# Batch 1's second gate product and residual products, moved in pieces between the first score units of batch 0

## The chip, the cores and the metric

The kernel runs on one core of one Trainium2 chip. The metric is the time of one execution on the device in microseconds (us). Engines are named as in the profile: PE is TensorE's matmuls, PEld its weight loads, DVE VectorE, ACT ScalarE, POOL GpSimd, and SP the engine that issues most transfers.

## The reference

Eight batches of 256 rows with 512 features pass through two layers, each with an attention part and a feed-forward part. All data are fp32.

```python
x = x + tanh(g_xattn[0]) * L0_xattn(layernorm(x), ctx)   # retention with decay masks, gate relu(x @ wg), product with wo
x = x + tanh(g_ffn[0])   * L0_ffn(layernorm(x))          # relu MLP plus an expert matrix times summed softmax weights
x = x + tanh(g_xattn[1]) * L1_xattn(layernorm(x), ctx)   # 8 heads of 32 rows, softmax over 512 features
x = x + tanh(g_ffn[1])   * L1_ffn(layernorm(x))          # shared MLP plus top-6 of 64 experts
```

What matters here stands in the first and the third line. In the first, with O the retention output:

```python
Y = (O - mean) / sqrt(var + 1e-3) * gamma + beta
W = relu(x @ wg_w)
return W * Y @ wo_w
```

In the third the scores of a head are `q.T @ k` over its 32 rows, 512 by 512, then a softmax and a product with the context.

## The kernel before

The program has three parts, one after the other on every engine. The first, `setup_and_scores`, runs over the batches once and leaves the mask sums A in `AT`, and values and normed rows in DRAM. The second, `main_loop`, takes each of the eight batches through the first layer (units `F.*`), the attention of the second layer (`T.*`, for the last batch `L.*`) and the routing of the last part (`R.*`). The third, `experts`, computes the 64 experts in pairs and adds up the outputs. All weights but the experts' stay in SBUF.

In `main_loop` the order of work is written out by hand. `ORDER` and `ENDING` are lists of units, each with a lag in batches; `schedule()` (L482) unrolls them, and edits the start by hand: units named in `early` are put behind a unit given as key, and those in `moved` are taken out of their old place. Every engine walks through the same list in `steps` (L553) and does its own share of a unit, so the list orders all engines, and an engine that has no share passes over the unit.

In the first round batch 0 has the machine nearly alone, and batch 1's first-layer units are used to fill it. The units of this case are, with their lines:

- `T.S0` to `T.S7` (scores, L1364): PE computes 4 heads of 32 rows against 512 columns, 4 matmuls side by side in the array, into the four banks of `quad`. DVE then takes the row maxima (L1057, `t_nmx<-banks`) over 2048 columns. There is one `quad`, so the next `T.S` waits for the maxima of the one before it.
- `T.P0` (L1074 to L1078, five small operations on DVE) splits the first four maxima into bf16 parts; `T.M0` (L1413) transposes them on PE, and ACT copies them to a row.
- `T.Q0`, `T.Q1`, ... (L1426, L1429): PE computes the scores once more, turned and shifted by the maxima, into the same `quad`; it waits until `quad` is free, and ACT takes exponentials from it (L857).
- `T.V0` (L1444): the product of the exponentials with the context.
- `F.gateA`, `F.gateB` (L1276): the two halves of `x @ wg`, 8 matmuls of 256 columns each; DVE multiplies each half with the normed retention output into `f_zT` (L976).
- `F.x1a`, `F.x1b` (L1266, `banks<-wo,f_zT`): the product with `wo` for rows 0 to 127 and 128 to 255, 4 matmuls of 512 columns each; DVE adds the residual into `f_xs` (L985).
- `F.stats2`, `F.norm2` (DVE, with a power on POOL), `F.turn2A`, `F.turn2B` (L1258): the next layer norm and its transposes.
- `F.next` (SP, L662 to L668): loads values, normed rows and x of the next batch, each after the last reader of its buffer.

An fp32 matmul leaves two records in the trace, so a unit of 4 matmuls is x8 in the rows. Three banks (`work`) go round among the other products; `occupants()` (L499) gives every unit that needs one the next bank in the order of the schedule, and the semaphore count at which the bank's last user has been read. The order of the schedule thus also sets who waits for whose bank. Where a product needs data of the other engines it waits with a count, as here for the residual product:

```python
if ready and k % 2 == 0:
    pe.wait_ge(ready, first + k // 2)
```

Of the kernel before, what the change touches and what calls it, by code (L numbers as in the profile page):

```python
# [14 lines left out]
P = 128  # L15
NB, S, D = 8, 256, 512
T = S // P
NT = NB * T
KC = D // P
# [3 lines left out]
G = 4  # L23
# [458 lines left out]
def schedule():  # L482

    units = [(name, s - lag) for s in range(STEPS) for name, lag in ORDER if 0 <= s - lag < NB]
    units[units.index(("F.gateA", 0))] = ("G.gateA", 0)
    units[units.index(("F.gateB", 0))] = ("G.gateB", 0)
    units.insert(units.index(("F.out1", 0)) + 1, ("G.second", 0))
    early = {("F.x1b", 0): (("G.out0", 1), ("G.out1", 1)), ("F.weight", 0): (("F.stats", 1), ("F.norm", 1)),
             ("F.norm3", 0): (("F.turnA", 1), ("F.turnB", 1), ("F.gateA", 1))}
    moved = [(f"F.{n}", 1) for n in ("out0", "out1", "stats", "norm", "turnA", "turnB", "gateA")]  # L490
    units = [u for unit in units if unit not in moved for u in (unit, *early.get(unit, ()))]
    return [("G.first", 0)] + units + ENDING


SCHEDULE = schedule()


# [56 lines left out]
def steps(stages):  # L554

    assert set(stages) <= {name for name, _ in SCHEDULE}
    for name, b in SCHEDULE:
        if name in stages:
            stages[name](b)


def main_loop(nc, io, outer, mid, v):
# [5 lines left out]
    wg, wo, wupT, wdnT, wmix, wg1, wsu, wsd = (v[n] for n in "wg wo wupT wdnT wmix wg1 wsu wsd".split())  # L568
# [13 lines left out]
    xnT = put("b_xnT", [P, KC, S], 85)  # L582
    xin = put("b_x", [P, T, D], 89)
    norm = put("f_norm", [P, T, D], 93)
    normT = put("f_normT", [P, KC, S], 97)
    hT = put("f_hT", [P, KC, S], 101)
    zT = put("f_zT", [P, KC, S], 105)
# [43 lines left out]
    def bank(name, b):  # L631
        return work[WORK[name, b][0]]
# [6 lines left out]
    W = {}  # L639
# [32 lines left out]
    def sync(sp):  # L672
# [37 lines left out]
        def shared_rows(b):  # L710
            sp.wait_ge(W["x1_ok"], 2 * NB)
            sp.wait_ge(W["nr_kept"], 16 * (UPS[-2] + 1))
            for k, c in enumerate(UPS[:-1]):
                sp.dma_start(nrT[k][:, :, :], nrT_d[c, :, :].rearrange("p (k s) -> p k s", k=KC)).then_inc(W["nr_in"], 16)

        steps({"F.keys": f_keys, "F.down1": loads_ahead, "T.cT": t_values, "F.next": f_next, "R.acc": r_acc, "R.keep": r_keep, "L.load": shared_rows})
        sp.wait_ge(W["pv_mm"], 8 * NB)
        sp.wait_ge(W["accst0"], 16 * 3)
# [3 lines left out]
    def gpsimd(pool):  # L722
# [70 lines left out]
        def last_rows(t, first, end):  # L793
            def stage(b):
# [3 lines left out]
            return stage  # L798

        steps({"R.stats": r_rsqrt, "F.stats": f_rsqrt(1), "F.stats2": f_rsqrt(2), "F.stats3": f_rsqrt(3),  # L800
               "T.add0": add(0), "T.add1": add(1), "T.sum0a": sum_up(0, 1), "T.sum0b": sum_up(0, 2), "T.sum0c": sum_up(0, 3),
               "T.sum1a": sum_up(1, 1), "T.sum1b": sum_up(1, 2), "T.sum1c": sum_up(1, 3),
# [4 lines left out]
    def scalar(act):  # L807
# [124 lines left out]
        for c in range(len(UPS)):  # L932
            stages[f"L.up{c}" if c else "L.up0d"] = shared_raw(c)
        steps(stages)
        assert not fills

# [299 lines left out]
    def tensor(pe):  # L1236
        mm, tr = nc.tensor.matmul, nc.tensor.transpose

        def open_bank(name, b):

            k, before = WORK[name, b]
            if before:
                pe.wait_ge(W[before[0]], before[1])
            return work[k]

        def open_quad(name, b):

            if QUAD[name, b]:
                s, n = QUAD[name, b]
                pe.wait_ge(W[s], n)  # L1250
# [18 lines left out]
        def by_features(dst, w, rhs, half, ready=None, first=0):  # L1269

            for j in range(2):
                o = 2 * half + j
                for k in range(KC):
                    if ready and j == 0 and k % 2 == 0:
                        pe.wait_ge(ready, first + k // 2)
                    ins = mm(dst[:, j * S:(j + 1) * S], w[:, k, o * P:(o + 1) * P], rhs[:, k, :], start=(k == 0), stop=(k == KC - 1))  # L1276
            return ins
# [22 lines left out]
        def f_gate(half):  # L1300
# [3 lines left out]
                by_features(open_bank(f"F.gate{'AB'[half]}", b), wg, xnT, half).then_inc(W["gate_mm"], 1)  # L1304
            return stage

        def first_gate(b):
            pe.wait_ge(W["xnT_in"], 16)
            pe.wait_ge(v["gate_in"], 16 * 3)
            by_features(quad[:, G - 1, :], wg, xnT, 0).then_inc(W["gate_mm"], 1)  # L1310
# [57 lines left out]
        def last_scores(name):  # L1368
            i, n, qs, halved = PIECES[name]
            g, m = n // KC, n % KC  # L1370

            def stage(b):
                if n in (0, KC):
                    pe.wait_ge(W["q_ok"], 2 * b + g + 1)
                if i == 0:
                    pe.wait_ge(W[f"key_in{b % 2}"], 16 * (b // 2 + 1))
                if name == "L.S1a":
                    for s, count in WORK[name, b]:
                        pe.wait_ge(W[s], count)
                open_quad(name, b)  # L1380
                dst = pair_b if halved else quad
                for q in range(qs.start, qs.stop):
                    r = slice(q * HD, (q + 1) * HD)
                    ins = mm(dst[:, q - qs.start, :], qry[b % 2][r, g, m * P:(m + 1) * P], key[b % 2][r, g, :], start=True, stop=True)
                ins.then_inc(W["s_mm"], 1)
            return stage
# [21 lines left out]
        def rows_of(g):  # L1408
            def stage(b):
                pe.wait_ge(W["nmp_ok"], 2 * b + g + 1)  # L1410
                dst = open_bank(f"{'TL'[b == LB]}.M{g}", b)[:, :].bitcast(BF16)
                for m in range(KC):
                    ins = tr(dst[:, m * P:(m + 1) * P], nmp[:, m, :, :].rearrange("p h k -> p (h k)"), ident16[:, :])  # L1413
                ins.then_inc(W["mT_mm"], 1)
            return stage
# [32 lines left out]
        def sums(g):  # L1448
            def stage(b):
                dst = open_bank(f"T.Z{g}", b)  # L1450
                pe.wait_ge(W["sum_ok"], 3 * (2 * b + g) + 3)
                for q in range(G):
                    ins = mm(dst[q * HD:(q + 1) * HD, :], ones32[:, :], psum0[:, q, :], start=True, stop=True)
                ins.then_inc(W["z_mm"], 1)
            return stage
# [61 lines left out]
        def r_pos(b):  # L1517
            pe.wait_ge(W["m_ok"], b + 1)
            dst = open_bank("R.pos", b)
            for t in range(T):  # L1520
                mm(dst[:, t * E1:(t + 1) * E1], before16[:, :], chosen16[:, t, :], start=True, stop=False)
                if t == 1:
                    mm(dst[:, t * E1:(t + 1) * E1], ones16[:, :], chosen16[:, 0, :], start=False, stop=False)
                ins = mm(dst[:, t * E1:(t + 1) * E1], ones16[:, :], cum16[b % 2][:, :], start=False, stop=True)
            ins.then_inc(W["pos_mm"], 1)

        stages = {"G.first": first_gate, "G.second": second_gate, "F.mix": f_mix, "T.M0": rows_of(0), "T.M1": rows_of(1), "T.Z0": sums(0), "T.Z1": sums(1),
                  "R.gates": r_gates, "R.pos": r_pos, "L.M0": rows_of(0), "L.M1": rows_of(1)}
        for t in range(T):
# [21 lines left out]
            stages[f"T.V{n}"] = weighted(n)  # L1551
        for name in PIECES:
            stages[name] = last_scores(name)
        steps(stages)

    v.update(W=W, quad=quad, work=work, pV=pV, xg=xg, eo=eo, xT=xT, e_acc=e_acc, diag=diag, shT=shT, raw=raw)
    return dict(sync=sync, gpsimd=gpsimd, scalar=scalar, vector=vector, tensor=tensor)


# [425 lines left out]
```

## Time and profile before

| | |
|---|---|
| median of 3 runs | 1055.82 us |
| lowest, highest | 1053.34 us, 1057.88 us |
| the profiled execution | 1054.74 us |
| its span, first to last instruction | 1053.0 us |
| PE busy | 993.8 us (94%) |
| PEld busy | 606.8 us (58%) |
| DVE busy | 603.7 us (57%) |
| POOL busy | 465.5 us (44%) |
| ACT busy | 335.0 us (32%) |
| mean granted clock of PE | 0.987 |

The profile is of one execution. A clock of 1.00 is 2.4 GHz, 0.50 is 1.2 GHz. Busy time of PE counts pipelined matmuls, so it says that something was under way, not at what rate; and the same matmul is longer at the lower clock. Idle time of an engine costs something only where the chain that ended last passes through it.

### The profile page before, as it was taken

How to read it: one execution, taken by the hardware profiler on the slowest of the kernel's cores; microseconds unless marked ns; L12 is line 12 of the kernel's file. 1: busy time of each engine (PE TensorE's matmuls, PEld its weight loads, DVE VectorE, ACT ScalarE, POOL GpSimd, SP SyncE). 2: the span in 40 equal slices, each digit the busy share in tenths (PEclk: the TensorE clock that was granted, in tenths of full speed). 3: DMA queues.
4: the chain of work that ended last, by engine and by line, in shares of the span. 5: the costliest groups of instructions: out<-in, count | busy, mean ns of one | idle time of the engine just before them, and what ended most of it. 6: DMA issues, size and time to landing. Idle time of an engine off the chain costs nothing.

```text
span 1053.0 us, 15353 instructions
## 1 busy us (share of the span) xinstructions
PE 993.8 (94%) x5629; PEld 606.8 (58%) x5630; DVE 603.7 (57%) x1249; ACT 335.0 (32%) x491; POOL 465.5 (44%) x457
## 2 busy tenths in 40 slices
PE   7999899999999999999999998895999999999887
PEld 6986445554554564564464462344777777776432
DVE  3334454675765765855846756743655556553566
ACT  3411023323224133233223332442434444443221
POOL 1000023724756657567577553462355555556000
PEclk9999899999999999999999999997999999999999
DMA  8893268598682581590530327556899999965998
GB/s 316 292 390 115 83 221 333 206 346 329 222 303 100 190 309 45 193 350 1 188 116 32 103 80 305 204 210 253 300 370 383 376 370 372 372 250 214 376 417 324
DMA packets 93622, 262.23 MB, mean 249 GB/s; under 512 B 10454, under 2 KB 10582, under 8 KB 92784
## 3 DMA queue, kind: packets, MB, share of 16 engines
q1 hardware_dynamic: 43760, 146.18, 38.0%
q10 hardware_dynamic: 31872, 63.97, 16.2%
q0 software_dynamic: 17920, 51.15, 12.4%
q8 instruction: 44, 0.72, 0.3%
q14 instruction: 26, 0.21, 0.1%
HBM read 129.91 MB, written 139.72 MB: 256 GB/s over the span
## 4 chain that ended last, share of the span: by engine, by line
PE 71%; DVE 7%; POOL 7%; DMA 7%; issue 4%; ACT 3%; SPq 0%; POOLq 0%; ACTq 0%; DVEq 0%
PE banks L1266 17%; PE banks L1861 11%; PE banks L1276 10%; PE banks L1850 6%; DMA e_eo<-y_d 6%; PE banks L1870 6%; POOL t_psum L766 5%; PE banks L1364 5%; PE banks L1426 5%; PE banks L1444 2%; DVE t_nmx L1057 2%; ACT t_probs L857 2%; PE banks L396 1%; PE banks L402 1%; PE banks L407 1%
## 5 line engine op out<-in xcount | busy, mean ns | idle before, releaser
L1684 POOL DMA_INDIRECT y_d<-e_eo,e_ids x128 | 124.5, 972 | 126.7 <-DVE e_eo L1781 94.0
L1057 DVE TENSOR_REDUCE t_nmx<-banks 128x4 f32<-128x2048 f32 x56 | 128.1, 2288 | 61.2 <-PE banks L1364 61.2
L766 POOL TENSOR_TENSOR t_psum<-t_psum,t_probs 128x512 f32<-128x512 f32 x104 | 128.5, 1267 | 63.4 <-ACT t_probs L857 62.6
L857 ACT ACTIVATE t_probs<-banks 128x2048 f32<-128x2048 f32 x56 | 105.2, 1878 | 141.0 <-PE banks L1429 117.1
L778 POOL DMA_INDIRECT xs_d<-r_norm,r_xaddr x96 | 96.4, 1004 | 46.5 <-issue 24.9
L736 POOL TENSOR_TENSOR f_rstd<-f_veps,mhalf 128x2 f32<-128x2 f32 x24 | 16.8, 699 | 149.0 <-DVE f_veps L955 149.0
L1426 PE MATMUL banks<-b_qry,b_key 32*128 32x512 f32 x512 | 73.0, 639 | 7.8 <-ACT t_probs L857 5.7
L1850 PEld LDWEIGHTS banks<-ident,e_xg 128*128 128x128 f32 x512 | 57.4, 144 | 32.6 <-issue 32.5
L1850 PE MATMUL banks<-ident,e_xg 128*128 128x128 f32 x512 | 64.4, 281 | 10.9 <-DMA e_xg<-xs_d 10.9
L766 POOL TENSOR_TENSOR t_psum<-t_probs,t_probs 128x512 f32<-128x512 f32 x52 | 66.5, 1315 | 12.1 <-DVE b_qry L1047 6.0
L1364 PE MATMUL banks<-b_key,b_qry 32*128 32x512 f32 x448 | 65.0, 650 | 7.0 <-DVE t_nmx L1057 5.3
L1775 DVE TENSOR_TENSOR e_hT<-banks,e_gate 64x256 f32<-64x256 f32 x64 | 27.0, 422 | 67.2 <-ACT e_gate L1698 67.2
L1266 PE MATMUL banks<-wmix,f_normT 128*128 128x256 f32 (+1 forms) x256 | 60.4, 388 | 0.3 <-ACT f_normT L826 0.3
L1276 PE MATMUL banks<-b_xnT,wg 128*128 128x256 f32 x256 | 60.4, 390 | 0.1
L1266 PE MATMUL banks<-wo,f_zT 128*128 128x512 f32 x128 | 58.6, 601 | 1.6 <-DVE f_zT L976 1.6
L1276 PE MATMUL banks<-f_normT,wupT 128*128 128x256 f32 x256 | 59.2, 385 | 0.0
L1266 PE MATMUL banks<-wdnT,f_hT 128*128 128x512 f32 x128 | 58.8, 604 | 0.0
L1276 PEld LDWEIGHTS banks<-b_xnT,wg 128*128 128x128 f32 x256 | 48.3, 193 | 16.8 <-issue 10.5
L1276 PEld LDWEIGHTS banks<-f_normT,wupT 128*128 128x128 f32 x256 | 47.5, 190 | 16.4 <-issue 10.5
L1266 PEld LDWEIGHTS banks<-wmix,f_normT 128*128 128x128 f32 x256 | 47.4, 190 | 16.3 <-issue 9.7
L1698 ACT ACTIVATE e_gate<-banks 64x256 f32<-64x256 f32 x64 | 24.2, 378 | 91.8 <-PE banks L1861 91.8
L1444 PE MATMUL banks<-t_probs,b_cT 128*32 128x512 f32 x416 | 52.0, 603 | 0.3 <-ACT t_probs L857 0.3
(223 smaller groups left out, 1633.0 us busy)
## 6 DMA issues: line engine op xcount, KB each, us to landing
xs_d<-zero ACTq DMA_DIRECT2D x32, 1056.0 KB, 6.7
e_xg<-xs_d SPq DMA_DIRECT2D x32, 1056.0 KB, 16.6
y_d<-zero ACTq DMA_DIRECT2D x24, 1024.0 KB, 7.6
e_xg<-y_d SPq DMA_DIRECT2D x16, 768.0 KB, 14.7
e_eo<-y_d SPq DMA_DIRECT2D x16, 768.0 KB, 14.4
wo<-in_wud SPq DMA_DIRECT2D x6, 768.0 KB, 12.5
wupT<-in_wud SPq DMA_DIRECT2D x6, 768.0 KB, 12.3
a_x<-in_x SPq DMA_DIRECT2D x8, 512.0 KB, 4.6
```

The costliest lines, as they stand in the source:

```text
L766: ins = g_.tensor_tensor(psum0[:, q, :], first[:, q, :], probs[s % NP][:, q, :], ALU.add)
L778: g_.indirect_dma_start(out=xs_d, out_offset=bass.IndirectOffsetOnAxis(ap=xaddr[b % 2][:, t, k:k + 1], axis=0), in_=normR[b % 2][:, t, :], ...
L857: A(probs[s % NP][:, :, :], quad[:, :, :], ACT.Exp, scale=SCALE1).then_inc(W["exp_ok"], 1)
L1057: V.tensor_reduce(nmx[g][:, m, :], quad[:, :, :], axis=AX.X, op=ALU.max, negate=True).then_inc(W["mx_ok"], 1)
L1266: ins = mm(dst, lhs[:, k, t * P:(t + 1) * P], w[:, k, :], start=(k == 0), stop=(k == KC - 1))
L1276: ins = mm(dst[:, j * S:(j + 1) * S], w[:, k, o * P:(o + 1) * P], rhs[:, k, :], start=(k == 0), stop=(k == KC - 1))
L1364: ins = mm(quad[:, q, :], qry[b % 2][r, g, m * P:(m + 1) * P], key[b % 2][r, g, :], start=True, stop=True)
L1426: mm(quad[:, q, :], key[b % 2][r, g, n * P:(n + 1) * P], qry[b % 2][r, g, :], start=True, stop=False)
L1444: ins = mm(pV[q * HD:(q + 1) * HD, :], cT[:, n, r:r + HD], probs[s % NP][:, q, :], start=(n == 0), stop=(n == KC - 1))
L1684: g_.indirect_dma_start(out=y_d, out_offset=bass.IndirectOffsetOnAxis(ap=ids[:, HC * p + n:HC * p + n + 1], axis=0), in_=eo[u][:, n, :], i ...
L1850: last = tr(dst[:, k * P:(k + 1) * P], xg[u][:, HT * e + t, k * P:(k + 1) * P], ident[:, :])
L1861: last = mm(pU[e][:, 0:CAP], wu[u][:, e, k, :], xT[p % 3][:, e, k, :], start=(k == 0), stop=(k == KC - 1))
```

## The change

The second gate product of batch 1 is split by output chunk into `G.gate0` (4 matmuls, behind `T.S0` of batch 0) and `G.gate1` (4, behind `T.S1`). `F.x1a` of batch 1 comes behind `T.S2`. `F.x1b` of batch 1 is split over its contraction into `G.x1b0` (2 matmuls, behind `T.S3`) and `G.x1b1` (2, behind `T.M0`). The units `F.gateB` and `F.x1b` of batch 1 stay in the list for DVE and for the plan of banks, and do nothing on PE. The arithmetic is the same, with the same number of matmuls.

```diff
--- before.py
+++ after.py
@@ -486,8 +486,10 @@
     units[units.index(("F.gateB", 0))] = ("G.gateB", 0)
     units.insert(units.index(("F.out1", 0)) + 1, ("G.second", 0))
     early = {("F.x1b", 0): (("G.out0", 1), ("G.out1", 1)), ("F.weight", 0): (("F.stats", 1), ("F.norm", 1)),
-             ("F.norm3", 0): (("F.turnA", 1), ("F.turnB", 1), ("F.gateA", 1))}
-    moved = [(f"F.{n}", 1) for n in ("out0", "out1", "stats", "norm", "turnA", "turnB", "gateA")]
+             ("F.norm3", 0): (("F.turnA", 1), ("F.turnB", 1), ("F.gateA", 1)),
+             ("T.S0", 0): (("G.gate0", 1),), ("T.S1", 0): (("G.gate1", 1), ("F.gateB", 1)), ("T.S2", 0): (("F.x1a", 1),),
+             ("T.S3", 0): (("G.x1b0", 1),), ("T.S4", 0): (("F.x1b", 1),), ("T.M0", 0): (("G.x1b1", 1),)}
+    moved = [(f"F.{n}", 1) for n in ("out0", "out1", "stats", "norm", "turnA", "turnB", "gateA", "gateB", "x1a", "x1b")]
     units = [u for unit in units if unit not in moved for u in (unit, *early.get(unit, ()))]
     return [("G.first", 0)] + units + ENDING
 
@@ -557,6 +559,11 @@
     for name, b in SCHEDULE:
         if name in stages:
             stages[name](b)
+
+
+def unless(skipped, stage):
+
+    return lambda b: None if b == skipped else stage(b)
 
 
 def main_loop(nc, io, outer, mid, v):
@@ -1304,6 +1311,26 @@
                 by_features(open_bank(f"F.gate{'AB'[half]}", b), wg, xnT, half).then_inc(W["gate_mm"], 1)
             return stage
 
+        def gate_part(j):
+            def stage(b):
+                dst = open_bank("F.gateB", b) if j == 0 else bank("F.gateB", b)
+                o = 2 + j
+                for k in range(KC):
+                    ins = mm(dst[:, j * S:(j + 1) * S], wg[:, k, o * P:(o + 1) * P], xnT[:, k, :], start=(k == 0), stop=(k == KC - 1))
+                if j == 1:
+                    ins.then_inc(W["gate_mm"], 1)
+            return stage
+
+        def x1_part(j):
+            def stage(b):
+                dst = open_bank("F.x1b", b) if j == 0 else bank("F.x1b", b)
+                pe.wait_ge(W["zT_ok"], 2 * b + 1 + j)
+                for k in range(2 * j, 2 * j + 2):
+                    ins = mm(dst[:, :], zT[:, k, P:2 * P], wo[:, k, :], start=(k == 0), stop=(k == KC - 1))
+                if j == 1:
+                    ins.then_inc(W["x1_mm"], 1)
+            return stage
+
         def first_gate(b):
             pe.wait_ge(W["xnT_in"], 16)
             pe.wait_ge(v["gate_in"], 16 * 3)
@@ -1551,6 +1578,10 @@
             stages[f"T.V{n}"] = weighted(n)
         for name in PIECES:
             stages[name] = last_scores(name)
+        for j in range(2):
+            stages[f"G.gate{j}"], stages[f"G.x1b{j}"] = gate_part(j), x1_part(j)
+        for name in ("F.gateB", "F.x1b"):
+            stages[name] = unless(1, stages[name])
         steps(stages)
 
     v.update(W=W, quad=quad, work=work, pV=pV, xg=xg, eo=eo, xT=xT, e_acc=e_acc, diag=diag, shT=shT, raw=raw)
```

On PE, the place is the start of batch 0's second-layer attention. `b_key,b_qry` are score units, `b_xnT,wg` gate products, `wo,f_zT` residual products, `ident,t_nmp` is `T.M0` and `b_qry,b_key` is `T.Q0`. Before:

```order
L1364 MATMUL banks<-b_key_69,b_qry_71 128x512 x12
L1276 MATMUL banks<-b_xnT,wg 128x256 x8
L1364 MATMUL banks<-b_key_69,b_qry_71 128x512 x4
L1266 MATMUL banks<-wo,f_zT 128x512 x4
L1364 MATMUL banks<-b_key_69,b_qry_71 128x512 x4
L1413 MATMUL banks<-ident,t_nmp 128x128 x4
L1266 MATMUL banks<-wo,f_zT 128x512 x4
L1426 MATMUL banks<-b_qry_71,b_key_69 128x512 x4
```

With the change, where lines are 7 to 27 higher and the pieces have the lines 1319 and 1329:

```order
L1391 MATMUL banks<-b_key_69,b_qry_71 128x512 x4
L1319 MATMUL banks<-b_xnT,wg 128x256 x4
L1391 MATMUL banks<-b_key_69,b_qry_71 128x512 x4
L1319 MATMUL banks<-b_xnT,wg 128x256 x4
L1391 MATMUL banks<-b_key_69,b_qry_71 128x512 x4
L1273 MATMUL banks<-wo,f_zT 128x512 x4
L1391 MATMUL banks<-b_key_69,b_qry_71 128x512 x4
L1329 MATMUL banks<-wo,f_zT 128x512 x2
L1391 MATMUL banks<-b_key_69,b_qry_71 128x512 x4
L1440 MATMUL banks<-ident,t_nmp 128x128 x4
L1329 MATMUL banks<-wo,f_zT 128x512 x2
L1453 MATMUL banks<-b_qry_71,b_key_69 128x512 x4
```

The three score units that stood in one block are now each followed by 4 matmuls of another product, and `T.S3` by 2; the last 2 stand between `T.M0` and `T.Q0`.

On DVE, in the same place, with the semaphores waited for: `t_nmx` are the maxima, `f_zT` the gate's product, `f_xs_74` the residual of batch 1. Before:

```order
L976 SCALAR_TENSOR_TENSOR f_zT<-banks,f_hT 128x512 [waits b_gate_mm,b_yT_ok]
L1057 TENSOR_REDUCE t_nmx<-banks 128x4 [waits b_s_mm] x3
L976 SCALAR_TENSOR_TENSOR f_zT<-banks,f_hT 128x512 [waits b_gate_mm,b_yT_ok]
L1057 TENSOR_REDUCE t_nmx<-banks 128x4 [waits b_s_mm]
L1074 CAST t_nmp<-t_nmx 128x16 [waits b_zero_ok,b_mx_ok]
L1075 TENSOR_TENSOR t_nmr<-t_nmx,t_nmp 128x16 [waits b_t_chain]
L1076 CAST t_nmp<-t_nmr 128x16 [waits b_t_chain]
L1077 TENSOR_TENSOR t_nmr<-t_nmr,t_nmp 128x16 [waits b_t_chain]
L1078 CAST t_nmp<-t_nmr 128x16 [waits b_t_chain]
L985 SCALAR_TENSOR_TENSOR f_xs_74<-banks,tg_x,b_x 128x512 [waits b_x_in,b_x1_mm]
L1057 TENSOR_REDUCE t_nmx<-banks 128x4 [waits b_s_mm]
L985 SCALAR_TENSOR_TENSOR f_xs_74<-banks,tg_x,b_x 128x512 [waits b_x1_mm]
```

With the change:

```order
L983 SCALAR_TENSOR_TENSOR f_zT<-banks,f_hT 128x512 [waits b_gate_mm,b_yT_ok]
L1064 TENSOR_REDUCE t_nmx<-banks 128x4 [waits b_s_mm] x2
L983 SCALAR_TENSOR_TENSOR f_zT<-banks,f_hT 128x512 [waits b_gate_mm,b_yT_ok]
L1064 TENSOR_REDUCE t_nmx<-banks 128x4 [waits b_s_mm]
L992 SCALAR_TENSOR_TENSOR f_xs_74<-banks,tg_x,b_x 128x512 [waits b_x_in,b_x1_mm]
L1064 TENSOR_REDUCE t_nmx<-banks 128x4 [waits b_s_mm]
L1081 CAST t_nmp<-t_nmx 128x16 [waits b_zero_ok,b_mx_ok]
L1082 TENSOR_TENSOR t_nmr<-t_nmx,t_nmp 128x16 [waits b_t_chain]
L1083 CAST t_nmp<-t_nmr 128x16 [waits b_t_chain]
L1084 TENSOR_TENSOR t_nmr<-t_nmr,t_nmp 128x16 [waits b_t_chain]
L1085 CAST t_nmp<-t_nmr 128x16 [waits b_t_chain]
L1064 TENSOR_REDUCE t_nmx<-banks 128x4 [waits b_s_mm]
```

The second `f_zT` moves from behind the third maxima to behind the second (the second residual follows the last row), and the first residual from behind the five operations of `T.P0` to ahead of the fourth maxima.

In the plan of banks, four units of this stretch change: `T.M0` of batch 0 and `F.x1b` of batch 1 change places between the third and the first bank, `F.turn2B` of batch 1 waits for `x1_ok` 4 in place of `mrow_ok` 1, and `F.mix` of batch 1 for `mrow_ok` 1 in place of `x1_ok` 4. No later unit gets another bank or another count. POOL's and SP's order is the same as before.

## Rows read from the trace of the kernel before

**Rows 1.** Waits of PE: line waiting, what ended it, total us, times, longest.
```profile
PE banks L1850 <- DMA e_xg<-xs_d: 10.9, 1, 10.9
...
PE banks L1364 <- DVE t_nmx L1057: 5.3, 3, 2.4
```

**Rows 2.** Stretch 300:400: stretch, length, busy us by engine (count), PEclk, DMA share, GB/s.
```profile
300.00:400.00 100.00, 98.87 (x596) 57.71 (x596) 61.30 (x133) 30.50 (x36) 64.30 (x58) 1.00 0.63 228
```

**Rows 3.** Chain that ended last, 115 to 170 us: start, length, line or line waited for.
```profile
115.74 0.87 PE banks L1258 x8
...
120.37 1.11 PE banks L1364 x8
...
121.50 2.30 DVE t_nmx L1057
...
123.85 1.19 PE banks L1364 x8
...
125.06 2.30 DVE t_nmx L1057
...
127.41 2.09 PE banks L1364 x8
129.50 4.82 PE banks L1276 x16
134.32 1.07 PE banks L1364 x8
135.39 3.63 PE banks L1266 x8
...
140.09 0.33 PE banks L1413 x4
140.42 3.49 PE banks L1266 x8
143.91 1.07 PE banks L1426 x8
...
147.17 1.14 PE banks L1426 x8
...
148.53 1.48 PE banks L1444 x8
150.01 1.90 PE banks L1258 x8
151.91 1.28 PE banks L1364 x8
...
157.91 3.65 PE banks L1276 x16
```

**Rows 4.** The same view as rows 2, four stretches around the change.
```profile
123.85:127.40 3.55, 1.14 (x8) 0.31 (x8) 2.29 (x1) 0.00 (x0) 0.00 (x0) 0.66 0.00 0
127.40:129.50 2.10, 2.09 (x9) 0.59 (x9) 0.00 (x0) 0.00 (x0) 0.00 (x0) 0.50 0.03 8
129.50:134.30 4.80, 4.80 (x20) 3.79 (x20) 2.29 (x1) 0.00 (x0) 0.00 (x0) 0.76 0.00 0
147.10:152.00 4.90, 4.83 (x32) 2.32 (x33) 1.00 (x2) 2.55 (x4) 1.55 (x3) 0.68 0.96 360
```

**Rows 5.** DVE in order of time: start, us busy, line, operation, tiles, [idle before].
```profile
134.43 0.69 DVE L976 SCALAR_TENSOR_TENSOR f_zT<-banks,f_hT 128x512 f32<-128x512 f32 x1 [2.58 <-PE banks L1276]
...
137.78 0.20 DVE L1074 CAST t_nmp<-t_nmx 128x16 bf16<-128x16 f32 x1
...
138.70 0.20 DVE L1078 CAST t_nmp<-t_nmr 128x16 bf16<-128x16 f32 x1
139.06 0.75 DVE L985 SCALAR_TENSOR_TENSOR f_xs<-banks,tg_x,b_x 128x512 f32<-128x512 f32 x1 [0.16 <-PE banks L1266]
...
147.31 1.00 DVE L999 TENSOR_SCALAR f_norm<-f_xs,f_mv,f_rstd 128x512 f32<-128x512 f32 x2 [0.80 <-POOL f_rstd L736]
```

**Rows 6.** Transfers issued by SP: start, us to issue, line, tiles.
```profile
89.86 0.38 SPq L668 DMA_DIRECT2D b_x<-in_x  x1
```

## The prediction

> **What bounds the kernel now.** I read the waits of PE first, then busy time by stretch, then the chain that ended last. The first two say that PE sets the pace: between 300 and 400 us it is busy 98.87 of 100 us at clock 1.00 [rows 2], and over the whole run its longest wait is 10.9 us for the experts' first transfer, while its waits for score maxima sum to 5.3 us in 3 [rows 1]. The chain shows where two of these lie [rows 3]: `T.S0` of batch 0 runs at 120.37, the maxima take DVE 2.30, `T.S1` follows at 123.85, the maxima 2.30 again, and `T.S2` starts at 127.41. There PE has no other work between the units, since `quad` is full and the next product in its order is behind `T.S2`. From then on every maximum is covered by a product: `F.gateB` at 129.50, `F.x1a` at 135.39, `F.x1b` at 140.42.
>
> These waits cost twice. The granted clock is 0.66 in 123.85 to 127.40, 0.50 in 127.40 to 129.50 and 0.76 in 129.50 to 134.30 [rows 4]: it fell to 1.2 GHz after PE had waited 2.4 us, worked 1.1 and waited again. `T.S2` took 2.09 where `T.S3` took 1.07, and `F.gateB` 4.82 where a product of the same shape takes 3.65 at full clock (the one at 157.91) [rows 3]. That is 1.02 + 1.17 = **2.2 us** lost to the clock.
>
> **The change, step by step.** Matmuls, bytes and weights are the same, so all of it is in when things run between the start of `T.S0` (120.37) and the start of `T.Q0` (143.91), 23.54 us [rows 3]. I rebuild this stretch.
>
> A score unit whose successor waits only for the maxima costs, from start to start, 1.11 on PE, 0.02 until DVE starts, 2.30 on DVE and 0.04 until PE starts: 3.48, which is also 123.85 less 120.37 [rows 3]. What else PE does in it is free up to 3.48 - 1.07 = 2.41.
>
> - `T.S0`, then half of the gate product: 4 matmuls, 3.65 / 2 = 1.83. Less than 2.41, so hidden, and the link is 3.48. PE still waits 0.58.
> - `T.S1`, then the other half, the same: 3.48.
> - `T.S2`, then `F.x1a` in full: 1.07 + 3.63 = 4.70, more than 3.48, so PE goes on without a wait.
> - `T.S3`, then 2 of 4 matmuls of `F.x1b`: 3.49 / 2 = 1.75, hidden: 3.48.
> - `T.S4`, `T.M0` (0.33) and the other 2 (1.75): 2.08, hidden: 3.48.
>
> The sum is 4 x 3.48 + 4.70 = 18.62 in place of 23.54: **4.9 us** less. Of these 2.2 are the clock, and 2.7 are waits: two of 2.41 go, and 0.58 + 0.58 + 0.66 + 0.33 = 2.15 are left or new.
>
> DVE gets two operations moved, each waiting, with maxima queued behind it. The second `f_zT` (0.69) now stands between the second and third maxima and waits for the second half of the gate product, which ends 1.83 after `T.S1`, ahead of the maxima's end; it then runs beside `T.S2`'s 1.07, cover 0.38. Were the cover gone, `T.S3` would still have the 1.24 by which `F.x1a` outlasts its maxima. The first residual (0.75) stands ahead of the fourth maxima [rows 5]. It waits for `F.x1a`, ends 0.16 + 0.75 after it, and `T.S3` takes 1.11 then, so 0.2 is left. It needs batch 1's x, issued at 89.86 [rows 6]. The five operations of `T.P0` run from 137.78 to 138.90, 1.12 [rows 5], between the fourth and fifth maxima, where `T.S4` gives 0.04 + 1.11 of cover: nothing to spare, so `T.M0` may start 0.1 late, inside the 0.33 that PE has there, and the fifth maxima with it. I take 0 for all, with 0.3 against it at most.
>
> The banks: `F.x1b` needs `zT_ok` 3 and `T.M0` `zT_ok` 4, both from `f_zT`, done some 7 us before. ACT gets nothing moved; its copy after `T.M0` (done by PE's last piece and a wait) and its zero-filling transfers come earlier with PE. SP's loads for batch 2 wait for the gate product and the residuals, which all end sooner, so nothing behind them in SP's queue is held.
>
> Behind `T.Q0` all keep their distances. The next late thing could be the norm of batch 1: the last residual starts with `T.Q0`, at 143.9, and the norm ends at 148.31 [rows 5], 4.4 later. With the change the residual starts when the fifth maxima end, again just as `T.Q0` starts; the transposes wait behind `T.Q1` and `T.V0` and start at 150.01 [rows 3], 1.7 after the norm. So that slack stays.
>
> One item is unpriced: the second fall of the clock. Between 147.10 and 152.00 the clock is 0.68 [rows 4]; the transposes took 1.90 where 8 took 0.87 at 115.74, and `T.S5` 1.28 in place of 1.07 [rows 3], 1.24 together, and `T.V0`'s 1.48 holds at most 0.74 of the same. It follows the 2 us that PE waits for the first exponentials, which the change leaves. I keep it. The bounds are 1.6 gained if it does not fall, and 1.1 lost if `T.Q1` too (1.14 to about 2.1) comes into it.
>
> **A rule that speaks against this.** What the rows show: for 100 us PE has short waits that sum to 1.13 and the clock is 1.00 throughout [rows 2], though each score unit there goes into the same `quad`. The Trainium skill, "TensorE: Matmul & The Clock Gate", section "A second HAM failure mode: psum-queue depth-cycling", says that many small idles of PE between groups of matmuls that cycle through PSUM banks can make the clock fall and rise again and again. By the rows, the four waits left here (0.33 to 0.66) are longer than the usual ones but far from the 2.4 after which it fell; the sum stays at 4.9. By that rule it would be the third rival's.
>
> **The rivals.** *The clock falls all the same, once.* If 125.0 to 131.8 stays at the lower level, gate piece two takes 3.65, `T.S2` 2.09 and the first 1.1 us of `F.x1a` advance half as fast. The start of `T.S3` moves from 120.37 + 11.66 = 132.03 to about 133.8, and 4.9 - 1.8 = 3.1 is left: 1051.6 for the profiled execution, 1052.7 on the median's level. For it: four waits of about half a us within 18 us are denser than what rows 2 hold. Against: PE is busy 2.9 of 3.48 there. 0.12.
>
> *The second fall goes away.* The wait of 2 us after `T.Q0` stands then against other neighbours in time. 4.9 + 1.6 = 6.5: 1049.3. For it: in a single execution the fall is a matter of where the wait lies. Against: nothing in its own surroundings changes. 0.13.
>
> *Slower: the clock stays low from `T.S0` to `T.Q0`.* Its place is the row of short waits. At the lower level PE's own work is the bound: 5 x 2.09 + 7.30 + 7.26 + 6.98 + 0.66 = 32.65 in place of 23.54, **+9.1**: 1064.9. It decides from the point where low time costs more than 4.9: with half of it lost and the 2.15 of waits absorbing the first of it, some 14 of the 18.6 us. Rows 2 and the 1.00 that follow the covered maxima speak against it. 0.03.
>
> *The gain is given back.* If the experts' first transfer (the wait of 10.9 [rows 1]) ended at a time of its own, PE would wait 4.9 more there: 1055.8, no change. Against: it reads rows that the last batch's routing has sent, which follows PE. The change would also do nothing if the pieces did not run where the order puts them, which it shows that they do. 0.07.
>
> **How the numbers follow.** The profiled execution took 1054.74, 1.1 below the median of 1055.82. The sum gives 1054.74 - 4.9 = 1049.8 for it, and 1055.82 - 4.9 = **1050.9** on the median's level, which I predict. The forecast has 0.65. Three runs lie within 2.5 of their median, so a median of few runs moves by about 1.3: the range is from 1049.3 - 1.3 = 1048.0 to 1052.7 + 1.3 = 1054.0.
>
> What a measurement can tell from no change is about 0.5%, 5.3 us, and the forecast lies 0.4 short of it. With the clock's lot and the spread of runs I give a third of the forecast's chance (0.21) to the far side. Faster by over 0.5%: 0.21 + 0.13 = 0.34. Slower: 0.03, and 0.02 out of the fourth rival: 0.05. Within: 0.61.
>
> **What would show it.** In the changed profile: no wait over 0.7 before `T.S1` and `T.S2`; clock 1.00 from `T.S0` to `T.Q0`; `T.S2` at 1.07; `T.S0` to `T.Q0` 18.6; the second `f_zT` right behind the second maxima; PE's waits for `t_nmx` small and many in place of three; everything from `T.Q1` on at its old distances. I am wrong in a step if a score unit waits for DVE longer than 0.7, if the clock is at 0.50 anywhere there, or if the stretch shrinks by 4.9 and the span does not.

## The result, and the profile after

| | before | with the change |
|---|---|---|
| median | 1055.74 us (18 runs) | 1052.37 us (18 runs) |
| lowest, highest | 1053.34, 1059.34 | 1048.73, 1054.81 |
| profiled execution, span | 1054.74, 1053.0 | 1051.30, 1049.5 |
| mean granted clock in it | 0.987 | 0.992 |

The ratio is 0.9967 with a 95% interval from 0.9958 to 0.9976: 3.5 us faster (2.5 to 4.4), in place of the 4.9 forecast. The interval excludes both no change and the forecast. The gain is less than the 0.5% that I took as the bound.

The chain that ended last in the changed kernel, in the stretch that answers to [rows 3] (start, length, what):

```profile
120.45 1.11 PE banks L1391 x8
...
121.59 2.30 DVE t_nmx L1064
123.89 0.04 issue
...
127.49 1.14 PE banks L1391 x8
128.63 3.63 PE banks L1273 x8
132.26 1.12 PE banks L1391 x8
...
133.40 2.30 DVE t_nmx L1064
135.70 0.14 issue
135.84 1.18 PE banks L1391 x8
...
137.03 2.30 DVE t_nmx L1064
139.34 0.14 issue
139.47 1.14 PE banks L1453 x8
...
147.27 3.65 PE banks L1273 x16
```

Every step stands in the order that was forecast. `T.S0` starts at 120.45, `T.Q0` at 139.47: 19.02 us, forecast 18.62, before 23.54. `T.S2` takes 1.14 in place of 2.09, since the clock no longer falls. Two links are 0.1 longer than 3.48: from 132.26 to 135.84 it is 3.58, from 135.84 to 139.47 it is 3.63. In both PE starts 0.14 after DVE's end (135.70, 139.34), where it is 0.04 at 123.89. The rest of the difference is in score units that take 1.14 to 1.19 behind a wait, where the sum has 1.07 or 1.11.

The same two views as in [rows 1] and [rows 4], of the changed kernel: PE's waits for the maxima, then busy time by stretch (length, busy us of PE, PEld, DVE, ACT and POOL, granted clock, DMA share, GB/s).

```profile
PE banks L1391 <- DVE t_nmx L1064: 2.0, 4, 0.6
...
PE banks L1453 <- DVE t_nmx L1064: 0.4, 1, 0.4
```

```profile
120.40:139.50 19.10, 17.14 (x81) 7.48 (x80) 14.65 (x14) 0.60 (x1) 0.00 (x0) 1.00 0.29 104
142.80:147.30 4.50, 4.50 (x37) 1.85 (x37) 0.80 (x2) 2.85 (x3) 1.05 (x1) 1.00 0.96 311
667.00:674.00 7.00, 7.00 (x37) 2.94 (x36) 2.58 (x18) 2.92 (x2) 0.00 (x0) 0.52 0.01 2
```

Three waits of 5.3 us in all have become four of 2.0, and one of 0.4 before `T.Q0`. One wait of just under 0.5 in both totals lies elsewhere in the run; in the stretch two of 2.42 have become 0.49, 0.49, 0.59 and 0.39, which is 1.96 in place of the forecast 2.15. The clock is 1.00 through the stretch, and in this execution behind `T.Q0` too, where it was 0.68 before [rows 4]. The last row is new: from 667 to 674 the clock is 0.52.

DVE in order of time, for [rows 5]:

```profile
127.35 0.68 DVE L983 SCALAR_TENSOR_TENSOR f_zT<-banks,f_hT 128x512 f32<-128x512 f32 x1
...
132.30 0.75 DVE L992 SCALAR_TENSOR_TENSOR f_xs<-banks,tg_x,b_x 128x512 f32<-128x512 f32 x1 [1.31 <-PE banks L1273]
...
135.72 0.21 DVE L1081 CAST t_nmp<-t_nmx 128x16 bf16<-128x16 f32 x1
...
136.64 0.20 DVE L1085 CAST t_nmp<-t_nmr 128x16 bf16<-128x16 f32 x1
137.03 2.29 DVE L1064 TENSOR_REDUCE t_nmx<-banks 128x4 f32<-128x2048 f32 x1 [0.19 <-PE banks L1391]
```

The second `f_zT` starts right at the end of the second maxima; it ends before `T.S2`'s result is there at 128.63. The first residual ends 0.35 before the fourth maxima can start. The parts of `T.P0` run from 135.72 to 136.84, and DVE is then idle for 0.19 until `T.S4` has ended, so they do not hold up the fifth maxima. The two operations that moved on DVE cost nothing.

**Where the gain went in this pair of executions.** From `T.S0` to the start of the product behind `T.S5` the changed kernel is 6.0 us shorter (147.27 - 120.45 = 26.82 against 153.19 - 120.37 = 32.82): 4.5 from the stretch and 1.5 because the second fall is absent. At the last batch's first turned score unit, 664.71 against 670.63, it is still 5.9 ahead. Here is the chain behind it, first of the kernel before, then of the changed one:

```profile
670.63 1.14 PE banks L1426 x8
...
674.02 1.14 PE banks L1426 x8
...
680.24 0.86 PE banks L1404 x8
681.10 1.07 PE banks L1426 x8
```

```profile
664.71 1.14 PE banks L1453 x8
...
668.85 2.02 PE banks L1453 x8
...
671.29 1.86 PE banks L1429 x8
673.16 1.23 PE banks L1431 x8
674.38 1.07 PE banks L1453 x8
...
678.00 1.07 PE banks L1453 x8
```

Until the third such unit, 681.10 against 678.00, 2.8 us are lost. The work is the same; in the changed kernel the second unit takes 2.02, and the product with the ones (line 1431, line 1404 before) 1.23 in place of 0.86. This is a fall of the clock, to 0.52 from 667 to 674, that the execution of the kernel before did not have. The rest of the run keeps the distance of 3.1 within 0.4: the spans differ by 3.5.

### The profile page after: what moved, and what is told of

It reads as the page before. It is cut to its first block, busy times and chain, and to the rows that moved or that the text cites. A ratio compares the mean times of both kernels' runs of the same rounds, so it can differ in the third digit from the quotient of the medians.

```text
span 1049.5 us, 15353 instructions
## 1 busy us (share of the span) xinstructions
PE 990.5 (94%) x5629; PEld 603.6 (58%) x5630; DVE 603.0 (57%) x1249; ACT 335.0 (32%) x491; POOL 465.1 (44%) x457
## 4 chain that ended last, share of the span: by engine, by line
PE 68%; DVE 8%; POOL 7%; DMA 7%; issue 6%; ACT 2%; SPq 0%; POOLq 0%; ACTq 0%; DVEq 0%
PE banks L1273 17%; PE banks L1892 11%; PE banks L1283 10%; DMA e_eo<-y_d 6%; PE banks L1881 6%; PE banks L1901 6%; POOL t_psum L773 5%; PE banks L1391 5%; PE banks L1453 5%; DVE t_nmx L1064 2%; PE banks L1471 2%; ACT t_probs L864 2%; DVE t_nmx L1073 1%; PE banks L1265 1%; PE banks L1456 1%
## 5 line engine op out<-in xcount | busy, mean ns | idle before, releaser
L1881 PE MATMUL banks<-ident,e_xg 128*128 128x128 f32 x512 | 63.9, 280 | 12.5 <-DMA e_xg<-xs_d 12.5
L1273 PE MATMUL banks<-wo,f_zT 128*128 128x512 f32 x120 | 54.9, 602 | 1.6 <-DVE f_zT L983 1.6
L1283 PE MATMUL banks<-b_xnT,wg 128*128 128x256 f32 x240 | 55.5, 384 | 0.1
L1283 PEld LDWEIGHTS banks<-b_xnT,wg 128*128 128x128 f32 x240 | 44.5, 190 | 14.6 <-issue 9.0
L1812 DVE COPY e_eo<-banks 128x512 f32<-128x512 f32 x64 | 44.3, 692 | 13.8 <-PE banks L1901 11.0
```

The lines of the kernel that those rows point to most:

```text
L1273: ins = mm(dst, lhs[:, k, t * P:(t + 1) * P], w[:, k, :], start=(k == 0), stop=(k == KC - 1))
L1881: last = tr(dst[:, k * P:(k + 1) * P], xg[u][:, HT * e + t, k * P:(k + 1) * P], ident[:, :])
```

## The experiments

Times are given as the ratio to the kernel before, with its 95% interval, and in us of 1055.8. The stretch is that from the start of `T.S0` to the start of `T.Q0` in the profile.

**What the clock alone is worth.** The kernel before, with work that nobody reads in the two bare waits:

```diff
+             ("T.S0", 0): (("H.warm", 0),), ("T.S1", 0): (("H.warm", 1),)}
...
+        def warm(n):
+            def stage(b):
+                for k in range(n):
+                    mm(pV[:, 0:256], ident[:, :], wg[:, k % KC, 0:256], start=True, stop=True)
+            return stage
...
+        stages["H.warm"] = warm(4)
```

> The kernel before, with four extra matmuls of 256 columns (a product with the identity whose result nobody reads, about 1.83 us) behind T.S0 and again behind T.S1 of batch 0. The order of the real work and the waits for the maxima stay. Theory 1, the clock part of the gain is real and typical: the clock stays at 1.00 from T.S0 to T.Q0, this stretch is 21.4 us in place of 23.5 (3.5 + 3.5 + 4.7 + 4.7 + 4.9), and over many runs the time falls by 2.2 us (0.2%). Theory 2, the fall of the clock in the profile of before was an expensive one and the average run pays less here: the stretch is 21.4 all the same, but the time over the runs falls by only about 1 us. Theory 3, what is saved at the start is lost to falls of the clock elsewhere: stretch 21.4, no change in the time.

Measured: ratio 0.9974 (0.9962 to 0.9986), 2.7 us less (1.5 to 4.0). The stretch is 21.42, its chain:

```profile
124.21 1.11 PE banks L1365 x8
...
131.24 1.14 PE banks L1365 x8
132.38 3.65 PE banks L1277 x16
...
145.63 1.07 PE banks L1427 x8
```

`T.S2` (at 131.24) takes 1.14 and `F.gateB` 3.65, with the waits for the maxima as long as before. So theory 1 holds: extra work in a wait gives 2.1 us in the stretch and, within the interval, the same over the runs. In this execution the fall behind `T.Q0` is absent too, though that wait is bare, so from `T.S0` to the end of `T.S5` it is 29.2 us against 32.8 before; how often that happens one profile can't tell. The start of `T.S0` at 124.21 in place of 120.4 is no part of this; it comes from the first 20 us of the execution (last section).

**Moving without splitting.** The kernel before, with this in the schedule, and the three units added to `moved`:

```diff
+             ("T.S0", 0): (("F.gateB", 1),), ("T.S1", 0): (("F.x1a", 1),), ("T.S2", 0): (("F.x1b", 1),)}
```

> The kernel before, with F.gateB, F.x1a and F.x1b of batch 1 moved whole behind T.S0, T.S1 and T.S2 of batch 0, nothing split. If splitting matters because a maximum covers only 2.4 us of other work, the stretch from T.S0 to T.Q0 is 4.7 + 4.7 + 4.6 + 3.55 + 3.6 = 21.1 us plus what the clock loses over the two bare waits of 2.4 that now stand before T.S4 and T.Q0, so at least 2.1 us worse than the change's 19.0. If only the moving matters and not the splitting, it is as fast as the change (19.0 in the stretch, 0.33% below before).

Measured: ratio 1.0011 (1.0002 to 1.0020), **slower than before** by 1.2 us (0.2 to 2.1). The stretch is 21.58, 2.0 less than before; but three bare waits now stand close together, before `T.S4`, `T.Q0` and `T.Q1`, and the chain shows what the clock takes:

```profile
120.33 1.07 PE banks L1365 x8
...
141.91 2.09 PE banks L1427 x8
...
146.40 2.09 PE banks L1427 x8
...
148.92 1.87 PE banks L1445 x8
150.79 1.85 PE banks L1259 x8
...
153.70 3.65 PE banks L1267 x16
```

`T.Q0` and `T.Q1` take 2.09 each, `T.V0` 1.87 and the transposes 1.85. From `T.S0` to the end of `T.S5` it is 33.4 us, against 32.8 before. The same matmuls, moved whole, give back all that they save and more. The clock's part was more than I expected there.

**Only the gate's half.** The change with the residual units back in their old places:

```diff
-             ("T.S0", 0): (("G.gate0", 1),), ("T.S1", 0): (("G.gate1", 1), ("F.gateB", 1)), ("T.S2", 0): (("F.x1a", 1),),
-             ("T.S3", 0): (("G.x1b0", 1),), ("T.S4", 0): (("F.x1b", 1),), ("T.M0", 0): (("G.x1b1", 1),)}
+             ("T.S0", 0): (("G.gate0", 1),), ("T.S1", 0): (("G.gate1", 1), ("F.gateB", 1))}
```

> Only the gate's half of the change: G.gate0 behind T.S0 and G.gate1 behind T.S1, the residual products where they were before. Expected from T.S0 to T.Q0: 3.5 + 3.55 + 3.55 (a bare wait of 2.4 before T.S3) + 4.7 + 4.9 = 20.2 us, with the clock at 1.00 because the wait stands alone, so some 1.2 us worse than the change. If one bare wait of 2.4 is enough for the clock to fall, T.S3 takes 2.1 and F.x1a more than 3.63, and the stretch is 21 to 22.

Measured: ratio 0.9992 (0.9976 to 1.0009), no difference that can be told from none. The twelve runs lie in groups: five from 1050.5 to 1051.6, the profiled one among them, three from 1054.5 to 1054.9 and four from 1057.1 to 1058.4, and their mean granted clocks overlap (0.989 to 0.992 in the lowest group, 0.988 to 0.990 in the highest). What the upper groups are, no trace shows. The stretch is 21.90: the one bare wait of 2.4 was enough.

```profile
127.17 1.19 PE banks L1390 x8
...
128.37 2.30 DVE t_nmx L1063
...
130.72 1.68 PE banks L1390 x8
132.40 4.74 PE banks L1272 x8
```

The clock fell after it; `T.S3` took 1.68 and `F.x1a` 4.74 in place of 3.63. So my sentence that it falls after two such waits was too mild. The profile of the kernel before shows this already, in two of its stretches:

```profile
123.85:125.00 1.15, 1.14 (x8) 0.31 (x8) 0.00 (x0) 0.00 (x0) 0.00 (x0) 1.00 0.00 0
125.00:127.40 2.40, 0.00 (x0) 0.00 (x0) 2.29 (x1) 0.00 (x0) 0.00 (x0) 0.50 0.00 0
```

The clock was down when the second wait began, not after it: one wait of 2.42 and `T.S1` stood ahead.

**Without the split of `F.x1b`.** The change with `("T.M0", 0): (("F.x1b", 1),)` in place of its two pieces.

> The change without the split of the second residual product: gate pieces behind T.S0 and T.S1, F.x1a behind T.S2, F.x1b whole behind T.M0. Expected from T.S0 to T.Q0: 3.5 + 3.55 + 4.75 + 3.55 (a bare wait before T.S4) + 4.9 = 20.25 us in place of 19.0, 1.2 us worse than the change over the runs; the extra 0.1 us that T.S4 and T.Q0 take behind the pieces of F.x1b in the change should be gone. If the split only makes waits and gives nothing, it is as fast as the change.

Measured: ratio 0.9995 (0.9983 to 1.0007), 0.5 us less than before, so about 3 us worse than the change (1.4 to 4.5) where 1.2 was expected. The profiled execution, 1051.92, is the fastest of the twelve; the others lie from 1053.6 to 1057.5, so the profile doesn't show where the others lost the rest. The stretch is 20.34, as expected; behind it, in this execution, `T.Q1` took 1.55 and `T.V0` 1.87. The 0.14 did not go away: here too PE starts `T.S4` 0.14 after the maxima. So it is not the pieces that make it.

**The change again, and with work behind `T.Q0`.** The first is the changed kernel as it is. The second puts `warm(4)` behind `T.Q0` of batch 0, in the wait for the first exponentials; the third adds three matmuls ahead of the third piece of the first shared product and two ahead of batch 6's routing transposes; the fourth adds 24 at the head of the expert part:

```diff
+             ... ("T.M0", 0): (("G.x1b1", 1),), ("T.Q0", 0): (("H.first", 0),)}
...
+                if c == 2:
+                    for k in range(3):
+                        mm(bank("L.up0a", b)[:, S:2 * S], ident[:, :], wsu[:, k, 0:256], start=True, stop=True)
...
+                if (half, b) == (0, LB - 1):
+                    for k in range(2):
+                        mm(dst[:, 0:256], ident[:, :], wsu[:, k, 0:256], start=True, stop=True)
...
+        for k in range(24):
+            mm(ring[0][:, 0:256], ident[:, :], wsu[:, k % KC, 0:256], start=True, stop=True)
```

> The changed kernel as it is, beside the others on this chip. If the falls of the clock are a matter of the single execution, the gain over before is again 3.4 us within a us, but the profile shows other falls than the first: the stretch from T.S0 to T.Q0 is again 19.0 with clock 1.00, while behind T.Q0, near 667 or near 720 us there may be one or none. If the falls follow from the order, they are at the same places as before.

Measured: ratio 0.9966 (0.9951 to 0.9981), 3.6 us (2.0 to 5.2), the first result again. Its profile has the stretch at 19.02 to the hundredth, and other falls than the first: none near 667, and one behind `T.Q0`. In the view of [rows 4], the stretch, the place behind `T.Q0` and the place near 667:

```profile
121.00:140.00 19.00, 17.08 (x77) 7.39 (x76) 14.58 (x14) 0.60 (x1) 0.00 (x0) 1.00 0.28 102
143.30:148.40 5.10, 5.03 (x32) 1.71 (x36) 0.87 (x2) 2.36 (x3) 0.94 (x1) 0.67 0.99 319
660.00:700.00 40.00, 36.57 (x300) 14.97 (x299) 22.99 (x67) 19.74 (x19) 19.33 (x22) 1.00 0.41 154
```

From `T.S0` to the end of `T.S5` it is 28.4 against the first's 26.8. The same program on the same data, and 1.6 us apart at one place and 2.8 the other way at another: where the clock falls is in part a matter of the single execution. Where it does fall behind `T.Q0`, it costs what it cost before: 9.4 us from `T.Q0` to the end of `T.S5`, against 9.3.

> The change, with four extra matmuls of 256 columns behind T.Q0 of batch 0 (result never read), in the wait of 1.95 us for the first exponentials. If this wait makes the clock fall in part of the runs, the fall behind it goes away in all: the clock is 1.00 from T.Q1 on, and the time over the runs is 0.5 to 1.6 us below the change's. If the fall there is rare, no change. If the extra work does not fit (1.83 of 1.95), T.Q1 starts up to 0.1 late.

Measured: ratio 0.9935 (0.9916 to 0.9954), 6.9 us less than before (4.9 to 8.9), all 6 runs between 1048.45 and 1049.79.

> The change with extra matmuls behind T.Q0, run again beside these. Expected: 3 us below the change, 6 to 6.5 below before, the spread of its runs within 2 us. If the first result (6 runs) was luck, it comes out nearer to 4.5 below before, which is the forecast for the change.

Measured: ratio 0.9940 (0.9920 to 0.9961), 6.3 us (4.1 to 8.4), on another chip. PE in order of time around `T.Q0`, of the first of the two:

```profile
139.94 1.14 PE L1453 MATMUL banks<-b_qry,b_key 32*128 32x512 f32 x8 [0.39 <-DVE t_nmx L1064]
...
141.23 1.99 PE L1526 MATMUL banks<-wg,ident 128*128 128x256 f32 x8
143.27 1.14 PE L1453 MATMUL banks<-b_qry,b_key 32*128 32x512 f32 x8
```

The extra matmuls (line 1526) end just as the exponentials do, and `T.Q1` starts at its old distance, 3.33 us after `T.Q0`. Matmuls that compute nothing take another 3.4 and 2.8 us off the change's 3.5, each uncertain by more than 2. No other version is faster by more than the noise.

> As the one with extra matmuls behind T.Q0, and three more ahead of the third piece of the first shared product and two ahead of batch 6's routing transposes, in the waits of 1.4 and 1.1 us near 660 us after which the changed kernel's profile lost 2.8 us to a fall of the clock that the profile of before did not have. If that fall is a matter of the single execution and the waits there, it is gone (clock 1.00 from 640 to 700) and the average gains 1 to 2 us over the run without these; if something else of the change makes it, it stays.

Measured: ratio 0.9946 (0.9926 to 0.9965), 5.7 us: no better than without the five further matmuls. The clock was 1.00 from 640 to 700 as expected, but so it was in the first profile without them, while the second had 0.83 between 660 and 670. The fall there comes and goes, and five more matmuls against it give nothing that these runs can tell.

> As the one before, and 24 extra matmuls (about 11 us) at the head of the third part, in the wait of 12.5 us for the experts' first transfer, which both kernels pass at 1.2 GHz and after which the transposes start at 0.50. Expected: clock 1.00 there, 1.5 to 2 us less than without them, together 3 to 5 us below the change. If the extra work comes late and delays the transposes, no gain or a loss of 1 us.

Measured: ratio 0.9935 (0.9916 to 0.9955), 6.9 us. That is 1.2 less time than the version before, to which it adds the 24, but uncertain by nearly 3, and just what the first version with work behind `T.Q0` has without this. A gain of 1.5 to 2 us is not shown. The clock was high at the head of the expert part, and PE, in order of time, ran into the next transfers:

```profile
711.38 10.52 PE L1921 MATMUL banks<-wsu,ident 128*128 128x256 f32 x48
722.63 1.97 PE L1895 MATMUL banks<-ident,e_xg 128*128 128x128 f32 x16 [0.72 <-DMA e_xg<-xs_d]
725.25 1.94 PE L1895 MATMUL banks<-ident,e_xg 128*128 128x128 f32 x16 [0.65 <-DMA e_xg<-xs_d]
```

The transposes (line 1895) now wait 0.72 and 0.65 us for transfers, time that the lower clock had filled with slower work. From `T.S0` to the first product behind these transposes it is 609.2 us, against 609.7 in the version before: here most of what the lower clock took stood beside a wait for data and cost nothing.

**Is the fall behind `T.Q0` the change's own?** The kernel before with `warm(4)` behind `T.Q0` alone, then behind `T.S0`, `T.S1` and `T.Q0`:

> The kernel before, with four extra matmuls of 256 columns behind T.Q0 of batch 0 alone (result never read). In the change the same addition was worth 3 us over the runs. Theory A: the change makes the fall of the clock behind T.Q0 more frequent, because shorter waits now stand ahead of it, and this is the part of the forecast gain that is missing; then the addition is worth clearly less here, 1 to 1.5 us below before. Theory B: the fall behind T.Q0 costs both kernels the same, 3 us, and the missing part went elsewhere; then this run is 3 us below before.

Measured: ratio 0.9998 (0.9985 to 1.0011), 0.2 us (from 1.6 faster to 1.2 slower). What is worth 3 us in the change is worth nothing here that the runs can tell, so theory B is out. Theory A fits the two results, but its reason is not shown. In this profile the fall behind `T.Q0` is gone, and from `T.S0` to the end of `T.S5` it is 31.7 us, 1.1 less than before. Whether the change makes that fall more frequent would need the profiles of many executions.

> The kernel before with four extra matmuls behind each of T.S0, T.S1 and T.Q0 of batch 0. The clock should stay at 1.00 from T.S0 to T.S5, as in the change with extra matmuls behind T.Q0, so the difference between these two is what the shorter waits alone are worth: 21.4 - 19.0 = 2.4 us in the stretch. Theory A: this run is 3.5 to 4.5 us below before, and the change with the extra work 2 to 2.5 below this. If the shorter waits are worth nothing at the end, both are equal, 6 us below before.

Measured: ratio 0.9970 (0.9953 to 0.9987), 3.2 us (1.4 to 5.0). The stretch is 21.42. The change with the same work behind `T.Q0` is at 6.9 and 6.3, so the shorter waits alone are worth 3.1 to 3.7 with an uncertainty of about 2.8, against 2.4 in the stretch. They do reach the end, by an interval that only just leaves out zero.

**Are the short waits what brings it about?** The change with one extra matmul behind each piece of `F.x1b`:

> The change, with one extra matmul of 256 columns (0.46 us) behind G.x1b0 and one behind G.x1b1, so that the waits of 0.59 before T.S4 and 0.39 before T.Q0 shrink to about 0.1 and 0. The wait of 1.95 behind T.Q0 stays bare. If the short waits ahead of it are what makes the clock fall behind it, the time over the runs is 1 us or more below the change's, in spite of 0.1 that T.Q0 may start late. If the wait of 1.95 alone decides, it is the change's time.

Measured: ratio 0.9958 (0.9941 to 0.9975), 4.4 us less than before (2.6 to 6.2). It is 0.9 below the change, but the intervals overlap widely, and its profile has the fall behind `T.Q0` all the same (`T.Q1` 1.89, `T.V0` 1.68). Undecided: the wait of 1.97 alone can do it, and whether the short ones ahead make it more frequent this doesn't show.

**Profiles and runs side by side.** From the start of `T.S0` to the end of `T.S5`, how much shorter than the 32.8 us of the kernel before, and the gain over the runs:

| version | in its profile | over the runs |
|---|---|---|
| the change, first and again | 6.0, 4.4 | 3.5, 3.6 |
| the change, work behind `T.Q0` (twice) | 6.0, 6.0 | 6.9, 6.3 |
| the same with work near 660 too, then at the experts too | 6.0, 6.0 | 5.7, 6.9 |
| the change, one matmul behind each piece of `F.x1b` | 4.4 | 4.4 |
| only the gate's half | 3.2 | 0.8 |
| without the split of `F.x1b` | 3.2 | 0.5 |
| whole units | -0.6 | -1.2 |
| before, work in the two bare waits | 3.7 | 2.7 |
| before, work behind `T.Q0` alone | 1.1 | 0.2 |
| before, work in all three | 3.7 | 3.2 |

From the end of `T.S5` to the end of the span it is 899.5 to 900.7 us in all fourteen profiles but the first of the change, which has 902.2 with its fall near 667. So what the profiles show of the differences stands ahead of that point. The runs follow it within 1.0 us, except for the first profile of the change, which loses 2.8 of its 6.0 near 667, and for the gate's half and the undivided `F.x1b`, whose gains over the runs lie 2.4 and 2.7 short for a reason that no profile shows.

## Why the prediction was right, and where it was off

- **The two bare waits, 2.7 us.** Right in kind. In the profile 2.3: two links are 0.1 and 0.15 longer than the 3.48 that I took for all four, the one of `T.S1` is 3.55, which [rows 3] had as 3.56 already, and `T.S2` with `F.x1a` is 4.77 in place of 4.70.
- **The clock in the stretch, 2.2 us.** Right in size: 1.00 throughout, and work in the two waits alone gives 2.7 us (1.5 to 4.0) over the runs. That was the part most open to doubt, as it rested on one execution. What the engine did before the fall I read wrongly: the clock fell after one bare wait, not two.
- **DVE's moved pieces, banks, queues at nothing.** Right.
- **"Behind `T.Q0` all keep their distances", with the second fall of the clock kept as it was.** This step is not borne out. The stretch gives 4.5 and the runs 3.5 (2.5 to 4.4), so some 1.0 us is missing, with an uncertainty of as much again. The term that I carried over unchanged, with bounds of 1.6 and 1.1, differs from execution to execution of one kernel. Work in the wait behind `T.Q0` is worth 0.2 us before, and with the change 3.4 and 2.8 (the differences of 6.9 and 6.3 to 3.5), uncertain by 1.4, 2.2 and 2.4. I read this as falls of the clock that come more often with the change, and that is argued, not shown. For it speaks the mean granted clock of the runs: 0.990 and 0.991 with the change, 0.993 and 0.992 with the work added to it, and 0.989 in the kernel before with the work and without. Against it, no profile of the change shows a loss behind `T.Q0` that the profile of before does not have, and the two profiled executions of the change took 1051.30 and 1050.76, 1.1 and 1.9 below their medians. Where the more usual executions, at 1052 to 1053, spend the rest stays open, and so does whether all of it is the clock.
- **The rivals.** The clock did not fall in the stretch in any of six profiles that have the change's stretch (it, its repetition and the four with work behind `T.Q0`), so rivals one and three are out here. The second, that the fall behind `T.Q0` goes away, is what the first profile shows and its repetition does not. The fourth is wrong in its form: the wait for the experts' first transfer grew from 10.9 to 12.5 in the first profile, but the time fell.
- **The rule on many short idles.** By the Trainium skill, "TensorE: Matmul & The Clock Gate", section "A second HAM failure mode: psum-queue depth-cycling", the clock could have fallen among four waits of 0.4 to 0.6, and there the trace disagrees: it stayed at 1.00. No run here shows the clock going up and down among short waits. The version with whole units is another case: its bare waits are of 2.5, 1.9 and 2.0 us, and the clock fell once, at 138.9, and stayed at 0.50 until 152.5.
- **The chances.** 3.5 us is within 0.5%, the likeliest case. The median lies in a range of 6 us, wide enough to take in a forecast that was 1.4 too large: the first 0.4 was in the stretch, the other 1.0 behind it.

## What to carry to other kernels

A wait on PE is priced twice, as idle time and as the clock's level after it; matmuls that compute nothing can buy back the second part alone, so a version with them tells how much of a gain is the clock's. Work that is moved into a wait should be cut to its size: here the same units moved whole were slower than not moved. And a term that one profile shows behind the place of the change is not a constant of the program; where it rests on the clock, take it from several executions before it enters a sum of 0.5%. Look also at where the profiled execution lies among the others: here it was in several versions among the fastest.

## What the runs showed of the hardware that I had not expected

**PE starts 0.1 us later out of a bare wait for two semaphores than out of one for a single one.** PE starts `T.S1`, `T.S2` and `T.Q1` 0.04 us after the engine that releases them, and `T.S4` and `T.Q0` 0.14 after. This is so in all profiles in which these waits are bare, with pieces before them or without. In the built program the difference is in the number of semaphores:

```
L1391 MATMUL banks<-b_key_69,b_qry_71 128x512 [waits b_mx_ok]
L1391 MATMUL banks<-b_key_69,b_qry_71 128x512 [waits b_mx_ok,b_q_ok]
```

The second form is `T.S4`'s; `T.Q0` waits for `b_mx_ok` and `b_mrow_ok`. Near the end, the fifth turned unit of the last batch, which waits for `b_mrow_ok` beside the exponentials, starts 0.14 after ACT (681.41), and the units beside it 0.04. No run isolates it.

**The start of an execution varies by nearly 4 us.** In the profile with work in the two bare waits of the kernel before, PE's first products of the run take nearly twice as long, though the clock's column reads 1.00 there. First that execution, then the same product in the kernel before (PE in order of time):

```profile
12.03 3.78 PE L402 MATMUL banks<-a_xnT,gram 128*128 128x256 f32 x8 [1.11 <-ACT a_xnT L294]
```

```profile
11.19 1.99 PE L402 MATMUL banks<-a_xnT,gram 128*128 128x256 f32 x8 [1.11 <-ACT a_xnT L294]
```

By `T.S0` it is 3.8 us behind. In the other thirteen profiles `T.S0` starts from 120.1 to 121.4. Two of that version's nine runs, the profiled one and another, lie 1.2 us above the others at the highest mean clock of the nine, 0.995. Of the spread of some 5 us between runs of one kernel, this and the falls in the middle are the parts that the profiles show.
